# Ternary weights by two signs on ScalarE, and four buffers instead of two in the feed-forward stages of a transformer layer

## The edit

Three things are changed. The ternary tile is the sum of two signs, sign(w - t) + sign(w + t), made on ScalarE with the threshold as a bias, in place of two comparisons on VectorE; it holds -2, 0, 2, and two scale factors are halved. The gate/up stage takes its PSUM banks and its SBUF buffers in turn from four pairs or sets, where it had two that changed every four groups. The down stage has four buffers of each kind where it had two.

```diff
-                sc[0:1, 14:15], sc[0:1, 8:9], 1.0 / 127.0, ALU.mult),
+                sc[0:1, 14:15], sc[0:1, 8:9], 1.0 / 254.0, ALU.mult),
...
-                sc[0:1, 16:17], sc[0:1, 10:11], 1.0 / 127.0, ALU.mult),
+                sc[0:1, 16:17], sc[0:1, 10:11], 1.0 / 254.0, ALU.mult),
...
-            for j in range(6):
-                col = 260 + j if j < 3 else 261 + j
-                bsrc = bass.AP(cst, col, [[384, 128], [0, 1024]])
-                S.op("vector", lambda v, d=afW2[:, TAUT + j * 1024:
-                                                TAUT + (j + 1) * 1024], s2=bsrc:
-                     v.tensor_copy(d, s2),
-                     reads=("cst",), writes=("taut",))
...
                     S.dma(("sync", "scalar")[p], buf, src_ap,
                           (f"wpa{p}",), (f"wpa{p}",))
...
-                    S.op("vector", lambda v, o=mp, b=buf, t4=tvt: v.tensor_tensor(
-                        o, b, t4, ALU.is_gt),
-                         reads=(f"wpa{p}", "taut"), writes=(f"tp{p}",))
-                    S.op("vector", lambda v, o=mq, b=buf, t4=ntvt: v.tensor_tensor(
-                        o, b, t4, ALU.is_lt),
-                         reads=(f"wpa{p}", "taut"), writes=(f"tq{p}",))
-                    S.op("gpsimd", lambda g, o=tn, a=mp, b=mq: g.tensor_tensor(
-                        o, a, b, ALU.subtract),
+                    S.op("scalar", lambda s, o=s1, b=buf, w2=wi: s.sign(
+                        o, b, bias=cst[:, 264 + w2:265 + w2]),
+                         reads=(f"wpa{p}", "cst"), writes=(f"tp{p}",))
+                    S.op("scalar", lambda s, o=s2b, b=buf, w2=wi: s.sign(
+                        o, b, bias=cst[:, 260 + w2:261 + w2]),
+                         reads=(f"wpa{p}", "cst"), writes=(f"tq{p}",))
+                    S.op("gpsimd", lambda g, o=tn, a=s1, b=s2b: g.tensor_tensor(
+                        o, a, b, ALU.add),
                          reads=(f"tp{p}", f"tq{p}"), writes=(f"tn{p}",))
...
                 for kc in range(16):
-                    p = kc % 2
-                    E = PAR[p]
                     for tb2 in range(4):
-                        bg, bu = pb[4 + 2 * p], pb[5 + 2 * p]
+                        q = (kc * 4 + tb2) % 4
+                        bg, bu = pb[q], pb[4 + q]
...
-                        gb = afF[:, GUH + p * 2048:GUH + p * 2048 + 512]
+                        gb = afF[:, GUH + q * 2048:GUH + q * 2048 + 512]
...
                 for kc in range(32):
-                    p = kc % 2
-                    E = PAR[p]
+                    p = kc % 4
                     ht = afG[:, HT + p * 512:HT + (p + 1) * 512]
```

More of the change, by code:

```diff
@@ L667, in w_tern_tiles @@
                           (f"wpa{p}",), (f"wpa{p}",))
[L668 to L671, removed]
+                    s1 = abW[:, p * 1024:(p + 1) * 1024]
+                    s2b = abW[:, 2048 + p * 1024:2048 + (p + 1) * 1024]
                     tn = abW[:, 4096 + p * 1024:4096 + (p + 1) * 1024]
-                    S.op("vector", lambda v, o=mp, b=buf, t4=tvt: v.tensor_tensor(
-                        o, b, t4, ALU.is_gt),
-                         reads=(f"wpa{p}", "taut"), writes=(f"tp{p}",))
-                    S.op("vector", lambda v, o=mq, b=buf, t4=ntvt: v.tensor_tensor(
-                        o, b, t4, ALU.is_lt),
-                         reads=(f"wpa{p}", "taut"), writes=(f"tq{p}",))
-                    S.op("gpsimd", lambda g, o=tn, a=mp, b=mq: g.tensor_tensor(
-                        o, a, b, ALU.subtract),
+                    S.op("scalar", lambda s, o=s1, b=buf, w2=wi: s.sign(
[6 more added lines that the diff above has]
+                        o, a, b, ALU.add),
                          reads=(f"tp{p}", f"tq{p}"), writes=(f"tn{p}",))
@@ L764, in build_nc @@
             nc.sbuf_tensor("abF", [128, 49152], BF16) as abF,
-            nc.sbuf_tensor("afF", [128, 16640], F32) as afF,
+            nc.sbuf_tensor("afF", [128, 20736], F32) as afF,
         ):
             WG0, WU0, ATL = 0, 16384, 32768
-            GUH, RMX0, RMX1 = 0, 4096, 6144
-            ABG, ABU = 8192, 10240
-            RA, RG, RU = 12288, 12416, 14464
+            GUH, RMX0, RMX1 = 0, 8192, 10240
+            ABG, ABU = 12288, 14336
+            RA, RG, RU = 16384, 16512, 18560
             for c in range(8):
@@ L822, in build_nc @@
                                    ATL + c * 2048 + (tb2 + 1) * 512],
-                               ("wgw", "atb"), (f"pb{4 + 2 * p}",),
+                               ("wgw", "atb"), (f"pb{q}",),
                                start=(c == 0), stop=(c == 7))
@@ L829, in build_nc @@
                                    ATL + c * 2048 + (tb2 + 1) * 512],
-                               ("wuw", "atb"), (f"pb{5 + 2 * p}",),
+                               ("wuw", "atb"), (f"pb{4 + q}",),
                                start=(c == 0), stop=(c == 7))
-                        gb = afF[:, GUH + p * 2048:GUH + p * 2048 + 512]
-                        gs = afF[:, GUH + p * 2048 + 512:GUH + p * 2048 + 1024]
-                        ub = afF[:, GUH + p * 2048 + 1024:GUH + p * 2048 + 1536]
-                        hb = afF[:, GUH + p * 2048 + 1536:GUH + p * 2048 + 2048]
+                        gb = afF[:, GUH + q * 2048:GUH + q * 2048 + 512]
+                        gs = afF[:, GUH + q * 2048 + 512:GUH + q * 2048 + 1024]
+                        ub = afF[:, GUH + q * 2048 + 1024:GUH + q * 2048 + 1536]
+                        hb = afF[:, GUH + q * 2048 + 1536:GUH + q * 2048 + 2048]
                         S.op("vector", lambda v, o=gb, b=bg, t4=tb2: v.tensor_tensor(
@@ L838, in build_nc @@
                             afF[:, ABG + t4 * 512:ABG + (t4 + 1) * 512], ALU.mult),
-                             reads=(f"pb{4 + 2 * p}", "ab"), writes=(f"gb{p}",))
+                             reads=(f"pb{q}", "ab"), writes=(f"gb{q}",))
                         S.op("scalar", lambda s, o=gs, i=gb:
                              s.activation(o, i, AF.Silu),
-                             reads=(f"gb{p}",), writes=(f"gs{p}",))
+                             reads=(f"gb{q}",), writes=(f"gs{q}",))
                         S.op("vector", lambda v, o=ub, b=bu, t4=tb2: v.tensor_tensor(
@@ L845, in build_nc @@
                             afF[:, ABU + t4 * 512:ABU + (t4 + 1) * 512], ALU.mult),
-                             reads=(f"pb{5 + 2 * p}", "ab"), writes=(f"ub{p}",))
+                             reads=(f"pb{4 + q}", "ab"), writes=(f"ub{q}",))
                         S.op("gpsimd", lambda g, o=hb, a=gs, b=ub: g.tensor_tensor(
                             o, a, b, ALU.mult),
-                             reads=(f"gs{p}", f"ub{p}"), writes=(f"hb{p}",))
+                             reads=(f"gs{q}", f"ub{q}"), writes=(f"hb{q}",))
                         rmx0 = afF[:, RMX0 + tb2 * 512:RMX0 + (tb2 + 1) * 512]
@@ L853, in build_nc @@
                             o, o, b, ALU.max),
-                             reads=(f"hb{p}", "rm0"), writes=("rm0",))
+                             reads=(f"hb{q}", "rm0"), writes=("rm0",))
                         S.op("vector", lambda v, o=rmx1, b=hb: v.tensor_tensor(
                             o, o, b, ALU.min),
-                             reads=(f"hb{p}", "rm1"), writes=("rm1",))
+                             reads=(f"hb{q}", "rm1"), writes=("rm1",))
                         kg = half * 16 + kc
@@ L861, in build_nc @@
                                          tb2 * 512:(tb2 + 1) * 512],
-                              hb, (f"hb{p}",), ("hs",))
+                              hb, (f"hb{q}",), ("hs",))
             S.op("vector", lambda v: v.tensor_single_scalar(
@@ L882, in build_nc @@
         with (
-            nc.sbuf_tensor("abG", [128, 36864], BF16) as abG,
-            nc.sbuf_tensor("afG", [128, 18560], F32) as afG,
-        ):
[L886 to L890, removed]
+            nc.sbuf_tensor("abG", [128, 38912], BF16) as abG,
+            nc.sbuf_tensor("afG", [128, 22656], F32) as afG,
+        ):
+            WD0, HQ, MD2 = 0, 32768, 34816
+            HT, G3, IC2, DD2 = 0, 2048, 4096, 6144
+            SYB, BDB, FFT = 8192, 10240, 12288
+            X1T, OUT = 16384, 17408
+            ROWW, RMH, RROW = 18432, 18560, 20608
             for kc in range(32):
```

## The computation

```python
x = x + attn(layernorm(x), Wq, Wk, Wv, Wo)      # block-sparse: 64 keys of the block + 16 global
x = x + ffn(layernorm(x), w_gate, w_up, w_down) # 1024 -> 4096 -> 1024

def _weight_quant(w):                           # ternary: -1, 0, 1 times the mean |w|
    scale = 1.0 / clip(mean(abs(w)), 1e-05)
    return clip(round(w * scale), -1.0, 1.0) / scale
def _act_quant(x):                              # 8 bits, scaled by the row's largest |x|
    scale = 127.0 / clip(max(abs(x), axis=-1), 1e-05)
    return clip(round(x * scale), -128.0, 127.0) / scale
def _bitlinear(x, w):
    return einsum('bsi,oi->bso', _act_quant(x), _weight_quant(w))
ffn = _bitlinear(silu(_bitlinear(x, w_gate)) * _bitlinear(x, w_up), w_down)
```

## Where the time went without the edit

| | before |
|---|---|
| time, median of 2 runs | 5657.95 us (5639.47 to 5676.43) |
| the profiled execution: its time, its span | 5683.07 us, 5681.5 us (core 6) |
| spans of the 8 cores | 5549.5 to 5681.5 us |
| PE / DVE / ACT / POOL busy, share of the span | 65% / 32% / 9% / 15% |
| PE waiting for the load of `ctx_scr`, 16 times | 539.6 us |
| tern loads on ACT's queue, issue to landing | 3.6 to 3.9 us |
| L676 (second comparison), mean of 96 | 2.316 us |
| L679 (difference on POOL), mean of 96 | 2.608 us |
| PE idle in the gate/up stage, in all | 351.2 us |
| of it ended by DMA of weights | 100.5 + 66.9 us |

### One profiled run, no edit

One profiled execution on the slowest core, in us unless ns is written; L12 is line 12 of the kernel. 1 busy time (PEld: TensorE's weight loads), 2 busy tenths in 40 slices (PEclk: granted clock), 3 DMA queues, 4 the chain that ended last, 5 costly groups with the idle time before them and its releaser, 6 DMA issues. The chain is left out here.

```text
span 5681.5 us, 39032 instructions; the slowest of 8 cores (5549.5 to 5681.5 us)
## 1 busy us (share of the span) xinstructions
PE 3679.4 (65%) x9799; PEld 1294.9 (23%) x9862; DVE 1807.3 (32%) x2092; ACT 506.4 (9%) x751; POOL 831.5 (15%) x627
## 2 busy tenths in 40 slices
PE   7786977868687886968843333433774577165555
PEld 2323333332333323333310010100110111011111
DVE  1012030120303022030245565551442244255555
ACT  1000000000000000000000000000010011032222
POOL 0000000000000000000014343330121122054444
PEclk9585765859596575857756666666998899576777
DMA  2001010010101001010043333434111211222222
GB/s 95 17 8 52 0 35 25 8 52 0 60 0 46 14 8 52 0 49 3 4 132 128 104 129 106 125 102 91 41 41 50 63 43 44 69 60 73 76 75 71
DMA packets 226550, 305.64 MB, mean 54 GB/s; under 512 B 128691, under 2 KB 145236, under 8 KB 226340
## 3 DMA queue, kind: packets, MB, share of 16 engines
q1 hardware_dynamic: 72550, 143.44, 8.3%
q10 hardware_dynamic: 142336, 121.66, 7.4%
q0 software_dynamic: 11456, 38.04, 2.1%
HBM read 185.36 MB, written 88.10 MB: 48 GB/s over the span
## 5 line engine op out<-in xcount | busy, mean ns | idle before, releaser
L247 PE MATMUL pb<-afA 128*128 128x256 f32 (+4 forms) x5184 | 1983.2, 492 | 253.8 <-ACT afA L584 13.9
L247 PEld LDWEIGHTS pb<-afA 128*128 128x128 f32 (+4 forms) x5184 | 809.0, 208 | 1426.6 <-issue 1411.5
L247 PE MATMUL pb<-abF 128*128 128x512 bf16 x2007 | 622.2, 385 | 351.2 <-DMA abF<-tu_scr 100.5
L260 DVE COPY afA<-pb 128x512 f32<-128x512 f32 (+1 forms) x128 | 87.9, 687 | 1928.9 <-PE pb L247 1857.3
L247 PE MATMUL pb<-afB 128*128 128x512 f32 x512 | 319.0, 713 | 562.8 <-DMA afB<-ctx_scr 539.6
L252 PE MATMUL pb<-cst,afA 64*80 64x64 f32 (+2 forms) x848 | 293.0, 371 | 324.6 <-DVE afA L260 211.2
L247 PE MATMUL pb<-abG 128*128 128x512 bf16 x1002 | 344.1, 477 | 245.6 <-DVE abG L961 230.0
L86 POOL DMA_DIRECT2D ctx_scr<-afA x16 | 13.2, 826 | 2676.5 <-ACT afA L257 2380.7
L247 PEld LDWEIGHTS pb<-abF 128*128 128x128 bf16 x2048 | 126.9, 97 | 847.6 <-issue 840.5
L847 POOL TENSOR_TENSOR afF<-afF 128x512 f32<-128x512 f32 x128 | 161.6, 1263 | 853.3 <-ACT afF L841 853.3
L257 ACT COPY afA<-pb 128x512 f32<-128x512 f32 (+1 forms) x128 | 74.4, 582 | 2202.5 <-PE pb L247 1883.2
(11 more groups left out here) (113 smaller groups left out, 1680.7 us busy)
## 6 DMA issues: line engine op xcount, KB each, us to landing
h_scr<-afF SPq DMA_DIRECT2D x128, 256.0 KB, 2.4
afG<-h_scr SPq DMA_DIRECT2D x128, 256.0 KB, 3.1
afW<-wg ACTq DMA_DIRECT2D x48, 512.0 KB, 3.9
afW<-wu ACTq DMA_DIRECT2D x48, 512.0 KB, 3.6
afW<-wd ACTq DMA_DIRECT2D x48, 512.0 KB, 3.7
afA<-x SPq DMA_DIRECT2D x16, 512.0 KB, 3.3
ctx_scr<-afA POOLq DMA_DIRECT2D x16, 512.0 KB, 5.3
afW<-wg SPq DMA_DIRECT2D x16, 512.0 KB, 4.0
```

What stands on the lines that cost most here:

```text
L247: st=start, sp=stop: t.matmul(o, l, r, start=st, stop=sp),
L260: S.op("vector", lambda v, d=dst, s2=src: v.tensor_copy(d, s2), reads=reads, writes=writes)
```

## Forecast, written ahead of the run

A chain to the ctx load bounds output projection, waits for PSUM banks slow gate/up, and GpSimd's order sets down. 5658 - 95 (earlier ctx load) - 6 (threshold tables) - 160 (banks) = 5397, called 5400 us, between 5310 and 5500.

## On the chip

The edit saved 3.4% of the run time.

The changed kernel takes 5476.33 us (median of 11 runs, 5430.9 to 5502.89), the kernel before 5676.15 us (10 runs) beside it: the ratio is 0.9658, 95% interval 0.961 to 0.9706, about 194 us less. That ratio leaves out the executions in which the cores of one die ran slower at a lower clock, so it is not quite the quotient of the two medians. The profiled execution took 5512.35 us. Its slowest core is core 5, where before it was core 6.

What follows compares the result with a forecast made beforehand.

Steps and rivals of the forecast that it cites:

- the stage that would gain nothing: Down stage: GpSimd's order of operations makes a round of 4.34 us, which more buffers don't alter; gain nothing.
- Both gains: Output-projection stage about 95 us for 16 token tiles, and gate/up stage 160 us.
- the sum: Whole kernel: 5658 - 95 - 6 - 160 = 5397 us, given as 5400 us.
- VectorE's round of 4.6 us: Gate/up stage: VectorE's work per group, near 4.6 us, just under the 4.9 us of the matmuls; hence 160 us, not 172.
- The predicted path: Output-projection stage: three weight tiles, ctx load, TensorE's work and tail set a token tile of about 57 us.
- The prediction's tile: Output-projection stage: the token tile read from the profile, where ScalarE is free 5.9 us before VectorE.
- the ctx load goes out 12 us after ScalarE is free: Output-projection stage: six signs of about 1.15 us plus one load of about 4 us precede the ctx load.
- a load of about 4 us in line with the signs: Output-projection stage: odd weight tiles are loaded by ScalarE's own queue, adding about 4 us before the ctx load.
- The earlier start of ScalarE: Output-projection stage: signs start 5.9 us before VectorE is free, so the ctx load goes 6 us earlier per tile.
- The 6 us for the threshold tables: Output-projection stage: filling the threshold tables is no longer needed, saving some 6 us.
- The other side: ScalarE's loads and table reloads cost 10 us a tile (160 us), TensorE's clock drops; about 5820 us; chance of slower 0.02.

## Looking back

### Why the prediction was right, and where its sizes were off

The time fell by 3.4%, from 5676 to 5476 us, where 5400 us were predicted with a range of 5310 to 5500 us. The direction, the split over the stages and the stage that would gain nothing were right. Both gains were predicted too large, by 36 us and by 27 us; another 18 us of the distance is the kernel before, which took 5676 us beside the changed one and 5658 us in the sum.

**The main cause: TensorE no longer waits for PSUM banks in the gate/up stage.** Before, four groups in a row used one pair of banks, and three of the four waited for VectorE to empty it, 0.80 us each by the profile. With the pairs taken in turn from eight banks the stage's matmuls fell from 935.3 to 811.2 us, 124 of the 194 us. With nothing but the banks changed they took 809.7 us and the kernel 0.9764 of its time (95% interval 0.9652 to 0.9875), so the added SBUF buffers of this stage had no part in it.

The size was off. The prediction took all the idle time in a full-clock window, 100 - 78.54 us for 16 groups or 1.34 us a group, for waiting on banks, and so 4.9 us for what would remain; it took 160 us in all. The group takes 5.19 us (308 matmuls in 100 us, clock 1.00), though no wait for VectorE is left. TensorE's idle time is not all a wait: 89.19 us of 100 are busy even in a stream that waits for nothing the profile names. And the window before held 16.25 groups by its 260 weight loads, four matmul records being missing, so a group took 6.15 us. The gain is 0.96 us a group, 123 us for 128 groups. The named waits alone would have been too small a guess, 96 x 0.80 = 77 us: a group that waited took 1.3 to 1.4 us more than one that did not (medians 6.58 and 5.22 us in the trace before), and 96 times that is 125 to 131 us. The prediction also held VectorE's round of 4.6 us for nearly a limit. It is none: VectorE waits 0.8 to 0.9 us for TensorE in each group.

**The second cause: the ctx load goes out earlier in the output-projection stage.** The stage fell by 74.4 us, and with the signs alone the kernel took 0.9909 of its time (95% interval 0.9871 to 0.9946). The predicted path holds, though not what was said to lie on it. The ctx load must wait for three weight tiles, the matmuls for the load, and everything else for them; in the timelines of eight cores the stretch from ScalarE's last quantising operation to the ctx load fell from 17.53 to 12.29 us, and the load, the matmuls and the tail kept their length. The period of a tile fell by 5.0 us where 6 was predicted, and the stage by 74 us where 95 was. The prediction's tile was one of the longer kind: in every second tile GpSimd does a subtraction that VectorE does in the others, and VectorE ends 5.9 us after ScalarE in those, 4.8 us in the others and 5.3 us on average.

That the ctx load goes out 12 us after ScalarE is free was predicted and came out, at 12.29 us, but by luck: two wrong details cancel. The prediction priced a load of about 4 us in line with the signs, since odd tiles are loaded by ScalarE's own queue. Hardly any of it is in line, since it runs ahead of its need: weight loads cost 0.93 us of waiting a tile. What takes its place is a wait for GpSimd of 3.58 us on average (4.68 us in the tile looked at), which stands at the store of the quantised activations until VectorE has finished them, and only then frees the first sign tile. With four sets of sign tiles this wait went and the stage took 831.3 us instead of 864.9 us; the rest of the 3.58 us was taken back by waits for the weight loads (0.6 us more) and a slower ctx load (7.17 instead of 6.56 us).

The earlier start of ScalarE, which the prediction held for the gain, is only a part of it. With the signs held back until the comparisons would have begun, the stage took 916.9 us: 52 of the 74 us went, and 22 us stayed (the stage scatters by about 8 us between executions). The 22 us are the shorter work per weight tile, even with weight loads that come late: signs that are held back also hold up the loads that ScalarE issues behind them, and waited 3.01 us a token tile for them instead of 0.93 us. By these waits about half of the 52 us is the earlier start itself (5.46 us less the 3.58 us for GpSimd, so 1.9 us a tile) and about half is the loads (2.1 us a tile). The timeline before shows a comparison of 1.22 us turned into one of 3.13 us once GpSimd works beside it, and GpSimd's own operation at 2.96 us:

```profile
3208.26 1.22 DVE L676 TENSOR_TENSOR abW<-afW 128x1024 bf16<-128x1024 f32 x1
...
3209.62 2.96 POOL L679 TENSOR_TENSOR abW<-abW 128x1024 bf16<-128x1024 bf16 x1 [1.32 <-DVE abW L676]
3210.53 3.13 DVE L676 TENSOR_TENSOR abW<-afW 128x1024 bf16<-128x1024 f32 x1
```

After the change a sign takes 1.13 to 1.15 us whatever GpSimd does, and GpSimd's addition takes 2.13 us. The Trainium skill's GPSIMD Engine Reference, Specifications, says that GpSimd shares its SBUF interfaces with VectorE, with contention when a VectorE instruction runs in a two-port mode or has two SBUF inputs. The trace agrees: 3.13 against 1.22 us for the comparison of two tiles, and 2.96 against 2.13 us for GpSimd.

The 6 us for the threshold tables that are no longer filled were not there to gain. The six copies took 4.53 us while TensorE was transposing Wo, and the first comparison came 26 us after them.

**The down stage gained nothing, as predicted, and for the predicted reason.** It took 661.3 us before and 660.6 us after, with a round of 4.34 us both times; with the banks alone or the signs alone changed, and two buffers here, it took 660.5 and 660.6 us. GpSimd takes product, then difference, step by step, and between them ScalarE's two operations have to pass; buffers don't change that order. With the product of the next step put ahead of the difference of this one, the stage took 583.4 us with four buffers, and 583.4 us with two.

**The other side** was to be a ScalarE that loses time to its loads and to reloads of its function table, and a lower clock under denser work. Neither came to much: the waits for weight loads were 0.93 us a token tile where the gain was 5.0. TensorE's granted clock in the compared windows of the gate/up stage was 1.00, its 2.4 GHz level, both times, with 89 us busy of 100 where it had been 78; outside the waits for weights the stage's mean was 0.95 to 1.00 on the eight cores before and 0.98 to 0.99 after. The profile counts five table loads on core 5 before and five after, although signs now stand between the logarithms and exponentials. The Trainium skill's ScalarE: Activation LUTs, Table sets, says that cheap functions, such as relu, copy, identity and abs, are in every set and that one set holds both exp and ln; the trace agrees, with no load among the 192 signs.

Left open is why a group of 16 matmuls takes 5.19 us when nothing is waited for. That the 52 us divide in halves between the early start and the loads that move with it rests on the waits in the traces; no run separates the two.

### What to carry to other kernels

Count the buffers by who holds them and in what order: two banks used four times in a row are two banks, though eight are there, and a deeper buffer brings nothing where an engine's program order makes the round. In a stage with a chain, look for the one transfer that waits for several small pieces of work, and count from the end of the engine that does them to its issue; here 5 us per tile lay in that one stretch. Before the idle share of a window is booked as gain, look for groups that do not wait in the same trace, and compare their pace with those that do: 5.22 against 6.58 us here, in three groups of four, which gives the gain of about 1 us a group. All that isn't busy was too much (1.34 us), and the waits by their releaser too little (0.80 us in three of four, 0.60 us a group).

### What the runs showed of the hardware

A stream of bf16 matmuls of 512 columns, each with a weight load of its own, ran at 100 us / 308 = 0.325 us a matmul at a granted clock of 1.00 (2.4 GHz), in the changed kernel and in the one with the banks alone, and no wait stood between them; earlier in the stage of the changed kernel it was 298 in 100 us. The Trainium skill's TensorE: Matmul & The Clock Gate gives 215.7 ns for back-to-back matmuls of this width at the full clock (Wait — 56ns, not 53.3ns?), and says that weight loads are pulled ahead so that they overlap (Step-by-step). This stream doesn't show that rate. An estimate from the page's 0.216 us and the 0.097 us that a weight load takes in the trace, one after the other, is 0.313 us, nearer to the 0.325 us; but whether the loads are the reason was not tested.

VectorE's operations on SBUF tiles took longer while GpSimd computed beside them. The second comparison took 1.22 us alone and 3.13 us beside GpSimd. In the down stage, with GpSimd's next product put ahead of its difference, the final subtraction took 692 ns alone and 1566 ns on average when GpSimd ran during more than half of it (cores 0 and 5). The TENSOR_SCALAR of that stage reads only one tile, and it took 415 ns alone and 1482 ns beside GpSimd; in the kernel before it was 428 and 1399 ns. So when two engines are made to overlap, the times of the trace before are a bound, not a forecast: 2.75 us of VectorE work per step became 3.55 us.
